# A graph network's first phase and its change to attention: who makes the experts' low parts, in what order the first graph is multiplied, and where the batch norm's last work stands

## What was changed

GpSimd makes every fourth low part of the experts' weights (tiles 3, 7, 11 and 15), the first between its two layer-norm steps and the others after the second, ahead of its splits of the adjacency; VectorE makes the other 12. For the first graph alone TensorE takes high times high, then the low part of h times the high weights, and then the high part of h times the low weights; it waits for all high parts ahead of the first pass and for all low parts ahead of the third pass of its first tile. The moments of the graphs 0 to 30 are summed to graph sums ahead of the last graph's moments, and those of the last graph alone after them. In the first phase scale and shift are spread to the graphs 0 and 1 only; the second phase's VectorE list begins with the spreading to the other 30, and GpSimd waits for it after its first adjacency doubling. One-hot, scale and shift are kept for that in the space of the moments. In the second phase GpSimd applies the batch norm of the first graph to two of its four tiles and ScalarE to the other two.

The diff without the semaphores' declarations and the passing of the new function to the second phase:

```diff
--- before
+++ after
@@ -152,6 +153,20 @@
             eng.wait_ge(which, value)
             eng.sem_inc(waits_passed, 1)
 
+
+        kept = out_moments[:].rearrange("p b k s -> p (b k s)")
+        kept_onehot = kept[:, 480:480 + E * B].rearrange("p (e b) -> p e b", e=E)
+        eab = kept[:, 480 + E * B:480 + E * B + 2 * E * KT].rearrange("p (s e k) -> p s e k", s=2, e=E)
+
+        def apply_bn_to(dve, bs, then):
+
+            count = bs.stop - bs.start
+            pv = kept[:, 0:E * KT * count].rearrange("p (b k e) -> p b k e", b=count, k=KT)
+            for s in range(2):
+                then(dve.tensor_tensor(pv, kept_onehot[:, :, bs].rearrange("p e b -> p b e").unsqueeze(2).to_broadcast([P, count, KT, E]),
+                                       eab[:, s].rearrange("p e k -> p k e").unsqueeze(1).to_broadcast([P, count, KT, E]), ALU.mult))
+                then(dve.tensor_reduce(bn_apply[:, s, bs], pv, AX_X, ALU.add))
+
         with ExitStack() as one:
             expert_hi = sb("expert_hi", [P, E * KT, D], F32R, one)
             expert_lo = sb("expert_lo", [P, E * KT, D], F32R, one)
@@ -227,7 +241,8 @@
                 load_adj(0, 1)
                 sp.wait_ge(h_ready, 1)
                 load_x(1, 0)
-                sp.wait_ge(expert_lo_ready, KT * E)
+                sp.wait_ge(expert_lo_dve, (KT - 1) * E)
+                sp.wait_ge(expert_lo_pool, E)
 
                 def pair(i, last):
 
@@ -299,8 +314,17 @@
                     pool.tensor_tensor(attn_lo[:, i], attn_raw[:], attn_hi[:, i].bitcast(F32),
                                        ALU.subtract).then_inc(attn_lo_ready, 1)
 
+                def expert_low(e):
+                    k = KT * (e + 1) - 1
+                    pool.wait_ge(expert_hi_ready, k + 1)
+                    pool.tensor_tensor(expert_lo[:, k], raw_w[:, k], expert_hi[:, k].bitcast(F32),
+                                       ALU.subtract).then_inc(expert_lo_pool, 1)
+
                 normaliser(0, 0)
+                expert_low(0)
                 normaliser(0, 1)
+                for e in range(1, E):
+                    expert_low(e)
                 split_adj(0, 0)
                 split_adj(0, 1)
 
@@ -438,10 +462,10 @@
                 choice = (logits_out, take_best, take_first)
 
                 def expert_low(e):
-                    for k in range(KT * e, KT * (e + 1)):
+                    for k in range(KT * e, KT * (e + 1) - 1):
                         dve.wait_ge(expert_hi_ready, k + 1)
                         dve.tensor_tensor(expert_lo[:, k], raw_w[:, k], expert_hi[:, k].bitcast(F32),
-                                          ALU.subtract).then_inc(expert_lo_ready, 1)
+                                          ALU.subtract).then_inc(expert_lo_dve, 1)
 
                 row_moments(0, 0)
                 expert_low(0)
@@ -471,47 +495,57 @@
                                 choice[n](ni, nu)
                         if not more:
                             count_graphs()
+                            graph_sums(slice(0, B - 1), B - 1)
+                            return
                         dve.wait_ge(out_t_ready, b + 1)
                         for k in range(KT):
                             op = dve.bn_stats(out_moments[:, b, k], out_t[:, u, k])
                         op.then_inc(out_moments_ready, 1)
 
+                def graph_sums(bs, ready):
+
+                    dve.wait_ge(out_moments_ready, ready)
+                    m = out_moments[:, bs].rearrange("p b k s -> p s k b")
+                    half = float(N // 2)
...
+                    then(dve.scalar_tensor_tensor(out=gsum[:, 1, :, bs], in0=gtmp[:, 0, :, bs], scalar=half, in1=gsum[:, 1, :, bs],
+                                                  op0=ALU.mult, op1=ALU.add))
+
+                def expert_sums():
+                    mask = onehot.unsqueeze(2).to_broadcast([P, E, KT, B])
+                    for s in range(2):
+                        then(dve.tensor_tensor(pick, gsum[:, s].unsqueeze(1).to_broadcast([P, E, KT, B]), mask, ALU.mult))
+                        then(dve.tensor_reduce(esum[:, s], pick, AX_X, ALU.add))
+
+                def last_graph():
+                    dve.wait_ge(out_t_ready, B)
+                    for k in range(KT):
+                        op = dve.bn_stats(out_moments[:, B - 1, k], out_t[:, 1, k])
+                    op.then_inc(out_moments_ready, 1)
+                    graph_sums(slice(B - 1, B), B)
+                    expert_sums()
...
+                    dve.tensor_scalar(evar, evar, BN_EPS, None, ALU.add).then_inc(bn_var_ready, 1)
+                    then(dve.tensor_copy(kept_onehot, onehot))
+                    dve.wait_ge(bn_inv_step, 1)
+                    then(dve.tensor_tensor(eab[:, 0], einv, bn_gb[:, 0], ALU.mult))
+                    then(dve.tensor_tensor(etmp, emean[:, 0], eab[:, 0], ALU.mult))
+                    then(dve.tensor_tensor(eab[:, 1], bn_gb[:, 1], etmp, ALU.subtract))
+                    apply_bn_to(dve, slice(0, 2), then)
+
                 pair(0, False)
                 with hinted(dve, 1, PAIRS - 1) as i:
                     pair(i, False)
                 pair(PAIRS - 1, True)
-
-
...
+                last_graph()
 
             @block.tensor
             def _(pe):
@@ -541,9 +575,13 @@
                 def support(i, u, t, w):
                     b = 2 * i + u
                     wait_past(pe, support_lo_ready, SP * b)
-                    for n, (s, m) in enumerate(HILO):
+                    first = isinstance(b, int) and b == 0
+                    for n, (s, m) in enumerate((HILO[0], HILO[2], HILO[1]) if first else HILO):
                         if (s, m) == (1, 0):
                             pe.wait_ge(ht_lo_ready, KT // HALF * (b + 1))
+                        if first and t == 0 and m == 1:
+                            pe.wait_ge(expert_lo_dve, (KT - 1) * E)
+                            pe.wait_ge(expert_lo_pool, E)
                         for k in range(KT):
                             weights = (expert_hi, expert_lo)[m]
                             op = pe.matmul(ps_support[:, t], ht_hl[:, u, s, k, t * P:(t + 1) * P],
@@ -572,7 +610,7 @@
                 transpose_h(0, 0)
                 pe.wait_ge(small_landed, 64)
                 route(0, 0)
-                pe.wait_ge(expert_lo_ready, KT * E)
+                pe.wait_ge(expert_hi_ready, KT * E)
                 take_index(0, 0)
 
                 def pair(i, last):
@@ -816,7 +856,7 @@
                              ).then_inc(scale_shift_ready, 1)
             wait_alone(pool, scale_shift_ready, b + 1)
             wait_alone(pool, landed[u], 32 * (i + 1))
-            for k in range(KT):
+            for k in range(HALF if isinstance(i, int) and b == 0 else KT):
                 op = pool.tensor_scalar(y[:, k], y[:, k], scale_shift[:, 0, k:k + 1], scale_shift[:, 1, k:k + 1],
                                         ALU.mult, ALU.add)
             op.then_inc(y_ready, 1)
@@ -863,6 +903,7 @@
 
         apply_bn(0, 0)
         double_adj(0, 0)
+        pool.wait_ge(bn_rest_step, 4)
 
         def near(i, u, at):
             for t in range(NT):
@@ -961,6 +1002,11 @@
         def far(i, u, at):
             pass
 
+        act.wait_ge(scale_shift_ready, 1)
+        act.wait_ge(landed[0], 32)
+        for k in range(HALF, KT):
+            act.activation(y[:, k], y[:, k], ACT.Identity, bias=scale_shift[:, 1, k:k + 1],
+                           scale=scale_shift[:, 0, k:k + 1]).then_inc(first_y_ready, 1)
         frames(act, steps_of(ACT_AT, ACT_EXP, ACT_HIGH), near, far)
 
     @block.vector
@@ -1078,6 +1124,14 @@
         def far(i, u, at):
             pass
 
+        step = [0]
+
+        def then(op):
+            step[0] += 1
+            op.then_inc(bn_rest_step, 1)
+            dve.wait_ge(bn_rest_step, step[0])
+
+        apply_bn_to(dve, slice(2, B), then)
         frames(dve, steps_of(DVE_AT, DVE_ADD, DVE_ZERO), near, far)
 
     @block.tensor
@@ -1085,6 +1139,8 @@
         def y_back(i, u, t):
             b = 2 * i + u
             if t == 0:
+                if isinstance(i, int) and b == 0:
+                    pe.wait_ge(first_y_ready, HALF)
                 pe.wait_ge(y_ready, b + 1)
                 wait_past(pe, scale_copied, 2 * (b - 1))
             else:
```

More of the change, by code:

```diff
@@ L99, in build @@
         expert_hi_ready = sem("expert_hi_ready")
-        expert_lo_ready = sem("expert_lo_ready")
+        expert_lo_dve = sem("expert_lo_dve")
+        expert_lo_pool = sem("expert_lo_pool")
         pads_ready = sem("pads_ready")
@@ L198, in build @@
             einv = tmp(E, KT)
-            eab = tmp(2, E, KT)
             etmp = tmp(E, KT)
@@ L477, in pair @@
                         op.then_inc(out_moments_ready, 1)
+                def graph_sums(bs, ready):
+                    dve.wait_ge(out_moments_ready, ready)
+                    m = out_moments[:, bs].rearrange("p b k s -> p s k b")
+                    half = float(N // 2)
```

(22 more changed lines are left out.)

## What the kernel has to compute

```python
h = jnp.maximum(_layernorm(x, axis=-1), 0.0)                 # x: 32 graphs x 256 x 512
scores = h.mean(axis=1) @ router_w + router_b                # first layer: one of 4 experts per graph
top1 = jnp.argmax(scores, axis=-1)
support = jnp.einsum('bnh,bhk->bnk', h, expert_w[top1])      # expert_w: 4 x 512 x 512
out = jnp.einsum('bnm,bmk->bnk', adj, support)
s  = jax.ops.segment_sum(out.sum(axis=1), top1, num_segments=4)
ss = jax.ops.segment_sum((out * out).sum(axis=1), top1, num_segments=4)
mean, var = s / cnt, ss / cnt - mean * mean                  # batch norm over all graphs of an expert
y = (out - mean[top1]) * rsqrt(var[top1] + eps) * gamma[top1] + beta[top1]
x = x + relu(y)
h = jnp.maximum(_layernorm(x, axis=-1), 0.0)                 # second layer: 16 heads of attention per graph,
x = x + attention(h, adj + adj, Wq, Wk, Wv, Wo)              # adj as the bias, with a residual
```

## Where the time went without the edit

| what | us |
| --- | --- |
| median of the timed runs | 1591.73 |
| profiled execution, its time | 1589.76 |
| profiled execution, its span | 1588.0 |
| TensorE busy | 1475.4 (93%) |
| VectorE busy | 1266.9 (80%) |
| ScalarE busy | 1229.2 (77%) |
| GpSimd busy | 1118.7 (70%) |
| last matmul of the first phase to the first transpose of the second: TensorE idle | 19.49 |

### One profiled run, no edit

The page is one execution under the profiler, slowest core; times in us unless marked ns, Lnnn a source line. Parts: engine busy times, 40 slices in busy tenths (PEclk is TensorE's granted clock), DMA queues, the critical chain, the costliest instruction groups (busy, mean ns, idle before and its releaser), DMA issues. The chain is left out here.

```text
span 1588.0 us, 53967 instructions
## 1 busy us (share of the span) xinstructions
PE 1475.4 (93%) x16642; PEld 1271.4 (80%) x16642; DVE 1266.9 (80%) x4209; ACT 1229.2 (77%) x3633; POOL 1118.7 (70%) x1387
## 2 busy tenths in 40 slices
PE   3999999993899999999999999999999999999985
PEld 2888888883788888888888888888888888888874
DVE  5555555554888898989989998989898899989884
ACT  4555555541888889988899998989888899989884
POOL 3333443432788888888888888888888888888864
PEclk9999999996999999999999999999999999999998
DMA  5443334422689877777777877777877777777876
GB/s 186 146 144 135 131 133 144 145 93 80 121 158 169 155 165 165 167 165 178 168 154 164 169 167 160 159 167 165 166 170 176 159 159 168 167 167 155 167 115 122
DMA packets 599204, 243.99 MB, mean 154 GB/s; under 512 B 545906, under 2 KB 562290, under 8 KB 599154
## 3 DMA queue, kind: packets, MB, share of 16 engines
q1 hardware_dynamic: 599154, 243.38, 67.9%
HBM read 75.52 MB, written 33.55 MB: 69 GB/s over the span
## 5 line engine op out<-in xcount | busy, mean ns | idle before, releaser
L849 POOL TENSOR_TENSOR prob<-prob 128x512 f16<-128x512 f32 x512 | 594.8, 1170 | 106.3 <-ACT prob L937 95.8
L929 ACT ACTIVATE prob<-a,least 128x256 f32<-128x256 f32 x1024 | 507.9, 499 | 2.6 <-POOL prob L849 1.6
L1018 DVE CUSTOM_DVE_ANT_0 a<-ps_s,bias 128x256 f32<-128x256 f32 x1024 | 375.0, 419 | 55.1 <-PE ps_s L1150 44.5
L1120 PE MATMUL ps_g<-h2t,attn_hi 128*128 128x256 f32 x2048 | 337.2, 287 | 3.0 <-DVE out_t L1006 2.3
L1026 DVE TENSOR_REDUCE nonzero<-a 128x2 f32<-128x512 f32 x512 | 336.9, 679 | 0.0
L937 ACT ACTIVATE prob<-prob 128x512 f16<-128x512 f32 x512 | 314.9, 622 | 7.5 <-DMA pt<-prob 4.6
L1120 PEld LDWEIGHTS ps_g<-h2t,attn_hi 128*128 128x128 f32 x2048 | 284.1, 190 | 13.5 <-DVE result L1050 7.3
L1169 PE MATMUL ps_o<-pt,v 128*32 128x256 f16 x6144 | 181.8, 274 | 31.3 <-POOL v L840 28.6
L1120 PE MATMUL ps_g<-h2t,attn_lo 128*128 128x256 f32 x1024 | 206.9, 284 | 0.0
L1169 PEld LDWEIGHTS ps_o<-pt,v 128*32 128x32 bf16 x6144 | 160.6, 97 | 45.8 <-issue 33.7
L929 ACT ACTIVATION_READ_ACCUMULATOR prob<-a,least 128x1 f32 x1024 | 194.4, 190 | 0.0
(11 more groups left out here) (109 smaller groups left out, 2594.2 us busy)
## 6 DMA issues: line engine op xcount, KB each, us to landing
x_in<-in_x SPq DMA_DIRECT2D x32, 512.0 KB, 4.3
out_t_scratch<-out_t SPq DMA_DIRECT2D x32, 512.0 KB, 3.0
h<-in_x SPq DMA_DIRECT2D x32, 512.0 KB, 4.8
out_t<-out_t_scratch SPq DMA_DIRECT2D x32, 512.0 KB, 3.9
out<-result SPq DMA_DIRECT2D x64, 256.0 KB, 2.3
adj_t_in<-in_adj_t SPq DMA_DIRECT2D x32, 256.0 KB, 3.3
adj_in<-in_adj SPq DMA_DIRECT2D x32, 256.0 KB, 4.9
pt<-prob SPq DMA_TRANSPOSE x512, 3.3
```

The source lines that it names most:

```text
L849: pool.tensor_tensor(prob16[:, h % 4, 1], prob[:, h % PROBS], prob16[:, h % 4, 0], ALU.subtract).then_inc(p_lo_ready, 1)
L929: op = act.activation(prob[:, h % PROBS, t], a[:, h % AS, t], ACT.Exp, bias=least[:, h % AS, t:t + 1], scale=-1.0, accum_out=row_sum[:, u, ...
L1018: op = dve.tensor_tensor_reduce(a[:, h % AS, t], ps_s[:, h % QUAD, t], bias[:, u, t], -1.0, BIG, ALU.add, ALU.min, least[:, h % AS, t:t + 1])
L1120: op = pe.matmul(ps_g[:, QK_BANK[t], w * N:(w + 1) * N], (attn_hi, attn_lo)[s][:, w * KT + k, t * P:(t + 1) * P], h2t[:, m, k], start=((s, ...
```

## Forecast, written ahead of the run

The prediction took TensorE's idle stretches, ahead of the first graph and between the phases, as where time is lost: 3.3 us and 3.8 us, together 7.1, gave 1584.6 us, between 1582.3 and 1587.6 in 8 cases of 10.

## Measured

About level: a run takes 0.44% less time than it did.

Five runs of the changed kernel gave a median of 1585.06 us (1582.91 to 1586.91), beside 1591.81 us of the kernel before (1590.79 to 1592.18, 5 runs): a ratio of 0.9956 with an interval from 0.9942 to 0.9971, so some 4.6 to 9.2 us less. The profiled execution, at 1582.91 us the fastest of the five, has a span of 1581.1 us where that of before had 1588.0.

A forecast was written before the change was run, and what follows sets the result against it.

The forecast's parts named there:

- the part between the phases: From the first phase's last matmul to the second's first residual, a chain through VectorE and GpSimd: 3.8 us saved in sum.
- TensorE starts 3.3 us earlier, and the first phase keeps it: Ahead of the first graph: TensorE begins at about 24.4 us, not 27.73; busy from 28 to 354, nothing takes it back.
- All low parts exist by the third pass: First graph: the first eight matmuls take over 3 us, by which time VectorE and GpSimd have made all low parts.
- The sums of one graph in place of 32 save 0.6: Between the phases: graph sums take 1.4 us, not 2.54; the other 31 delay the last moments by 0.5; 0.6 saved.
- The spreading to two graphs saves 2.7: Between the phases: spreading scale and shift, two passes of product and reduction, shrinks from 32 graphs to 2; 2.7 us saved.
- Half of GpSimd's tiles save 1.1: Between the phases: GpSimd's 2.17 us for four tiles becomes half, with ScalarE on the rest; 1.1 us saved.
- VectorE holds the first residual back by 0.6: Head of VectorE's second list: spreading to the other 30 graphs, some 3.4 us, delays the first residual by about 0.6.
- The second phase's rhythm stays: Second phase: the shift leaves the 32 graphs' staggered rhythm alone; the slower case, 1% lost per graph, ends at 1596 us.

## Afterwards

### Why the prediction was right, and where its steps missed

The main cause: TensorE's two long idle stretches became shorter. With the high weights first, it starts on the first graph at 24.45 us and not 27.73, and the way from its last matmul of the first phase to the first residual of the second takes 17.82 us and not 20.72, above all because scale and shift are spread to 2 graphs there and not 32. Together the traces are 5.43 us apart at the first residual, of 6.9 at the end and 6.75 in the medians (1591.81 to 1585.06). With the start alone changed the kernel took 1588.55 us (0.9974 of before), with the part between the phases alone 1586.87 (0.9963 of before). The forecast, 1584.6 us, was 0.5 us off, but the sum came out better than its terms, and that is partly luck: in the traces the start had kept 2.53 us of the forecast 3.3 by the end of the first phase, the part between the phases gave 2.90 of 3.8, and about 1.4 us came in the second phase, of which the forecast had nothing.

- *TensorE starts 3.3 us earlier, and the first phase keeps it.* It started 3.28 earlier; at the first aggregation 2.68 were left, at the phase's end 2.53. The term was sized too high against the trace of before: from the first matmul to the end of the first tile's support that trace took 4.22 us and the changed kernel 4.81, since the matmuls started 0.43 us apart for longer before the clock rose and they went to 0.23. That moment moves from trace to trace: two further kernels with the old order took 4.86 and 5.17 there, and four more with the new order 4.49 to 5.28. By the mean of three starts with the old order (36.36) and five with the new (33.37), the aggregation comes 3.0 us earlier.
- *All low parts exist by the third pass.* They did (25.80 against 28.03). But the quarter on GpSimd, counted among the reasons, had no part in it: with VectorE making all 16 again they were there at 26.90, and the aggregation started at 33.15.
- *The sums of one graph in place of 32 save 0.6.* They saved 0.96: seven small operations took 1.03 us, not the estimated 1.4, and the sums of the other 31 delay the last moments by 0.55, as forecast.
- *The spreading to two graphs saves 2.7.* It saved 2.64.
- *Half of GpSimd's tiles save 1.1.* This step failed. GpSimd was done 0.53 us later than with all four (3.21 against 2.68 us from the start of its list). The forecast gave the spreading to the other 30 graphs a price on VectorE and none on GpSimd, which runs beside it: with that spreading left out, the copy took 0.19 us and not 1.04, two tiles 1.10 and not 1.85, and the residual came 1.65 us earlier. The Trainium skill, in "SBUF — State Buffer", section "SBUF: two separate sides", says that a VectorE operation with two inputs in SBUF, the on-chip memory, and a GpSimd operation that reads it hold a shared pair of ports in turn, each for its whole instruction. The trace agrees as far as it goes: the copy ends at 370.30, right behind VectorE's product of two such inputs at 370.23; the first tile, beside a reduction of one input, took 0.56 us, and the second, beside the second product, 1.31. ScalarE's two tiles were still worth 0.98 us: with all four on GpSimd the residual stood at 18.80 us.
- *VectorE holds the first residual back by 0.6.* It did not by VectorE's own time: the transposes that the residual needs ended at 373.71, VectorE's spreading at 372.71. The same spreading held the residual back through GpSimd, by 1.65.
- *The second phase's rhythm stays.* A pair of graphs took 0.08 us less (13 pairs 948.25 us against 949.31), which makes about 1.1 us of the gain and filled in for what the terms above lacked. In the kernel before, the second of two small VectorE operations of the layer norm started 0.136 us after the first (once 0.396) in one of the four row tiles of 14 of the 16 pairs, and GpSimd waits for it; everywhere else, and in the traces of all seven other kernels, whose VectorE lists differ in length ahead of it, it was 0.071. Ten memsets added ahead of it in the kernel before, with nothing else changed, came with the same loss of the pause (13 pairs 947.62 us). That the place in the list makes the pause is not settled, since the kernel before was profiled once. The Trainium skill, "Runtime: NRT & Kernel Launch", section "Instruction fetch mechanics", says that each engine's instructions are fetched in blocks and that crossing a block's edge is mostly hidden; that the pause is such an edge no run here shows.

### What to carry to other kernels

Work that is moved off the critical chain to the head of the next stage still runs beside something: price it on the engines that work beside it, not only on its own: here VectorE's spreading held the first residual back by 1.65 us through GpSimd. Before parts of a job are shared out among engines, look whether a change of order in the consumer already hides all of it; here it did. A gain of a few microseconds is read from marks in the trace (last matmul to first residual), since single times of one kernel lay 4 to 7 us apart.

### What the runs showed of the hardware

After its wait of 11 to 14 us at the start, TensorE's matmuls of one shape started 0.427 us apart, and 0.232 apart from the moment at which the record of the granted clock begins with the full level. That moment came from 2.92 to 5.49 us after the first matmul in eight traces, so that the first tile's support took from 4.22 to 5.28 us. For the time ahead of the first entry the granted clock is given as 1.00, though the matmuls ran at the slow spacing there. GpSimd's copy of 128x8 took 1.04 us beside a VectorE product of 0.98 us, and 0.19 without one. The spread of the times sat largely at the end of the kernel: the slowest run of the kernel with the start alone changed met a granted clock of 0.77 over its last 40 us and 0.97 over the 50 before, where the changed kernel's profiled run had 0.81 over its last 36 and 1.00 over the 50 before. And in one kernel out of eight a VectorE instruction in a loop was late by 0.065 us in nearly every iteration, with no wait ahead of it.
